# Two-layer graph attention and mean aggregation: a later place for the joined sums, and another order of work where the mean begins

### What does this kernel compute?

```python
# x: (8192, 64) f32; adj: (8192, 8192) int32, symmetric, with values 0 and 1
h = relu(layernorm(x))
outs = [h]
for i in range(2):                       # the two attention layers
    Wh = outs[-1] @ W[i]
    e = leaky_relu(u[:, None] + v[None, :] + c)      # u, v, c from Wh, lin_w, lin_b, attn
    att = softmax(where(adj > 0, e, -9e15), axis=1)
    outs.append(0.2 * h + 0.8 * elu(att @ Wh))
x = x + concat(outs) @ mlp_w + mlp_b
h = relu(layernorm(x))
a = (adj == 1)
x1 = a @ h / a.sum(1)                    # "the mean"
out = x + concat([x1, h]) @ weight + bias
```

### What does the change do?

In the first layer's loop `take_joined` is issued behind the first conversion of its chunk, and PE's transpose of codes in that chunk (r = 2) comes behind the second unit. In the second layer's last three chunks `degree_weights` and `split_y(0..4)` are placed a chunk earlier or so, and one more of them is done there. Where the mean begins, the order of mask halves, rows and products is another one, on all three engines; `sums_out` and `row_scales` are cut into their on and off parts. No operation of the arithmetic is added or dropped; `split_y(4)` does on DVE alone what `scaled_y(4)`, `cast_y(4)` and `low_y(4)` did on DVE and ACT.

```diff
@@ -651,7 +651,7 @@
                                          pb[:, :].rearrange("p (t s c) -> p t s c", s=2, c=C)[:, :, 0, :], ACT.Copy, scale=winv).then_inc(q_out, 1)
 
                 def cast_y(c):
-                    act.wait_ge(ys_a, c - 3)
+                    act.wait_ge(ys_a, c - 4)
                     nc.scalar.activation(wf16[:, grp(c), 0:C], yb, ACT.Copy).then_inc(ys_h, 1)
 
                 def high_last_h3(e):
@@ -665,13 +665,12 @@
                     nc.scalar.activation(hcat[0][:, :, 0:C], hb[(NG + e) % 2][:, :, :], ACT.Copy, scale=hq[:, 1, 0:1]).then_inc(hi2_r, 1)
 
                 take_last_h3(5)
-                cast_y(4)
                 take_y(5, 0, tpb)
+                high_last_h3(6)
                 take_y(5, 1, tpb)
+                take_last_h3(6)
                 cast_y(5)
                 row_exp(2 * NG - 1)
-                high_last_h3(6)
-                take_last_h3(6)
                 high_last_h2(7)
                 take_y(6, 0, tpb)
                 take_y(6, 1, bank[6])
@@ -1056,7 +1055,7 @@
                     ec.sync()
                     nc.vector.tensor_tensor(av[:, :, 0:C], tpb[:, :].rearrange("p (t c) -> p t c", c=C), bb[:, :, 0:C], ALU.add).then_inc(mn_r, 1)
 
-                def sums_out(E):
+                def on_sums_out(E):
                     l, e = E // NG, E % NG
                     ec.sync()
                     if E <= NG:
@@ -1066,23 +1065,36 @@
                         dve.wait_ge(on_sum, 4 * E + i + 1)
                         nc.vector.tensor_reduce(rsum[:, 2 * i:2 * i + 2, 0, :], bank[i][:, 0:2 * WC].rearrange(
                             "p (t j c) -> p t c j", t=2, j=3), AX.X, ALU.add).then_inc(on_out[l], 1)
+
+                def off_sums_out(E):
+                    l, e = E // NG, E % NG
                     for i in range(3):
                         nt = min(3, IT - 3 * i)
                         dve.wait_ge(off_sum, 3 * E + i + 1)
                         nc.vector.tensor_reduce(rsum[:, 3 * i:3 * i + nt, 1, :], bank[4 + i][:, 0:nt * WF].rearrange(
                             "p (t j c) -> p t c j", t=nt, j=2), AX.X, ALU.add).then_inc(off_out[l], 1)
 
-                def row_scales(E):
+                def on_scales(E):
                     l, e = E // NG, E % NG
-                    f = rowf[:, grp(e), :]
-                    n_on, n_off = (IT * e + 4, IT * e + 3) if l == 0 else (4 * (e + 1), 3 * (e + 1))
-                    dve.wait_ge(on_out[l], n_on)
-                    dve.wait_ge(off_out[l], n_off)
+                    dve.wait_ge(on_out[l], IT * e + 4 if l == 0 else 4 * (e + 1))
                     if e == 0:
                         dve.wait_ge(w_on, (l + 1) * NCH)
                     ec.sync()
-                    ec.mark(nc.vector.tensor_tensor(av[:, :, :], rsum[:, :, 0, :], f[:, :, 0:1].to_broadcast([P, IT, CE]), ALU.mult))
-                    ec.mark(nc.vector.tensor_tensor(bb[:, :, :], rsum[:, :, 1, :], f[:, :, 1:2].to_broadcast([P, IT, CE]), ALU.mult))
+                    ec.mark(nc.vector.tensor_tensor(av[:, :, :], rsum[:, :, 0, :], rowf[:, grp(e), 0:1].to_broadcast([P, IT, CE]), ALU.mult))
+
+                def off_scales(E):
+                    l, e = E // NG, E % NG
+                    dve.wait_ge(off_out[l], IT * e + 3 if l == 0 else 3 * (e + 1))
+                    ec.sync()
+                    ec.mark(nc.vector.tensor_tensor(bb[:, :, :], rsum[:, :, 1, :], rowf[:, grp(e), 1:2].to_broadcast([P, IT, CE]), ALU.mult))
+
+                def sums_out(E):
+                    on_sums_out(E)
+                    off_sums_out(E)
+
+                def row_scales(E):
+                    on_scales(E)
+                    off_scales(E)
 
                 def lonely(E):
                     ec.sync()
@@ -1201,12 +1213,12 @@
                     on_mask(0, n, 0)
                     on_mask(0, n, 1)
                     off_mask(0, n, 0)
-                    if g > 0 and r == 2:
-                        take_joined(g - 1)
                     if n + 1 < NCH:
                         split_rest(0, n + 1)
                     if ahead:
                         convert(n + 3, 0)
+                    if g > 0 and r == 2:
+                        take_joined(g - 1)
                     off_mask(0, n, 1)
                     if g > 0 and r == 1:
                         weight_sums(g - 1)
@@ -1246,8 +1258,10 @@
                 on_mask(1, 0, 1)
                 off_mask(1, 0, 0)
                 off_mask(1, 0, 1)
-                sums_out(e)
-                row_scales(e)
+                on_sums_out(e)
+                on_scales(e)
+                off_sums_out(e)
+                off_scales(e)
                 lonely_add(e)
                 lonely(e)
                 lonely_mean(e)
@@ -1417,7 +1431,7 @@
                     nc.vector.tensor_tensor(yb, hw[:, grp(c), 0:C], wide(ymul[:, grp(c)]), ALU.mult).then_inc(ys_a, 1)
 
                 def low_y(c):
-                    dve.wait_ge(ys_h, c - 3)
+                    dve.wait_ge(ys_h, c - 4)
                     nc.vector.tensor_tensor(wf16[:, grp(c), C:2 * C], yb, wf16[:, grp(c), 0:C], ALU.subtract).then_inc(w_y, 1)
 
                 for n in range(NT):
@@ -1514,15 +1528,16 @@
                             normal_2(g - 2)
                         if r == 4:
                             high_3(g - 2)
-                    if n == NT - 2:
-                        old_x(7)
-                    if n == NT - 2:
+                    if n == NT - 3:
                         degree_weights()
                         split_y(0)
                         split_y(1)
-                    if n == NT - 1:
+                    if n == NT - 2:
+                        old_x(7)
                         split_y(2)
                         split_y(3)
+                    if n == NT - 1:
+                        split_y(4)
 
                 def mix(i):
                     M = 2 * NT + i - NX
@@ -1557,67 +1572,68 @@
                         mix(i + 1)
 
                 pick_half(0)
+                pick_half(1)
+                squared(6)
+                variances(6)
                 sums_out(NG + 7)
-                pick_half(1)
+                pick_half(2)
                 row_scales(NG + 7)
-                scaled_y(4)
                 x_and_y(5, 0, tpb)
+                pick_half(3)
                 lonely_add(NG + 7)
-                low_y(4)
-                pick_half(2)
                 lonely(NG + 7)
-                squared(6)
+                roots(6)
+                pick_half(4)
+                normal_2(6)
                 x_and_y(5, 1, tpb)
                 lonely_mean(NG + 7)
-                pick_half(3)
-                variances(6)
+                pick_half(5)
+                low_3(6)
+                lonely_add(NG + 7)
+                denominators(NG + 7)
+                pick_half(6)
                 scaled_y(5)
-                lonely_add(NG + 7)
-                pick_half(4)
+                attend(NG + 7)
+                pick_half(7)
                 low_y(5)
-                roots(6)
-                denominators(NG + 7)
-                pick_half(5)
-                attend(NG + 7)
-                normal_2(6)
-                pick_half(6)
-                low_3(6)
+                pick_half(8)
                 elu(NG + 7)
                 residual(NG + 7)
-                pick_half(7)
+                pick_half(9)
                 x_and_y(6, 0, tpb)
                 x_and_y(6, 1, bank[6])
                 low_2(7)
-                pick_half(8)
                 scaled_y(6)
-                pick_half(9)
+                pick_half(10)
                 low_y(6)
+                pick_half(11)
+                base(5)
+                pick_half(12)
+                base(6)
                 new_x(7)
                 means(7)
-                pick_half(10)
                 centred(7)
                 squared(7)
-                pick_half(11)
+                pick_half(13)
                 variances(7)
                 roots(7)
-                pick_half(12)
+                pick_half(14)
                 normal_2(7)
-                pick_half(13)
+                pick_half(15)
                 low_3(7)
-                pick_half(14)
-                pick_half(15)
                 pick_half(16)
                 pick_half(17)
+                pick_half(18)
                 x_and_y(7, 0, tpb)
                 x_and_y(7, 1, bank[6])
-                pick_half(18)
+                pick_half(19)
                 scaled_y(7)
-                pick_half(19)
+                pick_half(20)
                 low_y(7)
-                for s in range(20, 24):
-                    pick_half(s)
-                    if s > 20:
-                        base(s - 16)
+                pick_half(21)
+                base(7)
+                pick_half(22)
+                pick_half(23)
 
                 def mean_sums(g):
                     b = fin[g % 2]
@@ -1860,9 +1876,9 @@
```

(10 more changed lines are left out.)

### Where does the old version spend its time?

The page is one execution under the profiler, slowest core; times in us unless marked ns, Lnnn a source line. Parts: engine busy times, 40 slices in busy tenths (PEclk is TensorE's granted clock), DMA queues, the critical chain, the costliest instruction groups (busy, mean ns, idle before and its releaser), DMA issues. The chain is left out here.

```text
span 1728.6 us, 50394 instructions
## 1 busy us (share of the span) xinstructions
PE 1557.8 (90%) x21853; PEld 1507.8 (87%) x21853; DVE 1509.0 (87%) x2448; ACT 1298.6 (75%) x1488; POOL 81.7 (5%) x118
## 2 busy tenths in 40 slices
PE   2477898989898988889789999999999999899999
PEld 2377888888798888888789999999999999799999
DVE  7899999999999999999799877879688788866665
ACT  3777899999899898998689999999999996200000
POOL 1100000101010010101000000000000000000000
PEclk9589999999999999999889999999999999999999
DMA  7988999999999999997121212122121211023231
GB/s 272 358 311 311 379 383 399 355 411 384 411 368 402 383 388 410 366 408 276 56 51 44 62 39 62 39 69 62 39 63 38 63 33 50 2 78 91 86 94 45
DMA packets 112397, 351.82 MB, mean 204 GB/s; under 512 B 8720, under 2 KB 16944, under 8 KB 112176
## 3 DMA queue, kind: packets, MB, share of 16 engines
q1 hardware_dynamic: 88736, 300.07, 45.9%
q0 software_dynamic: 8960, 29.43, 6.0%
q10 hardware_dynamic: 14480, 19.11, 3.0%
HBM read 321.26 MB, written 27.33 MB: 202 GB/s over the span
## 5 line engine op out<-in xcount | busy, mean ns | idle before, releaser
L505 ACT ACTIVATE region<-ub,bigv 128x1024 uint8<-128x1024 f32 x1024 | 1096.2, 1150 | 28.7 <-PE bank L1750 11.3
L1744 PE MATMUL bank<-wsplit,region 128*128 128x195 bf16 x8192 | 786.9, 250 | 33.5 <-DVE region L977 29.4
L1744 PEld LDWEIGHTS bank<-wsplit,region 128*128 128x128 fp8e3 x8192 | 695.4, 99 | 48.7 <-DVE region L977 23.7
L1750 PE MATMUL bank<-wsplit,region 128*128 128x130 f16 x8192 | 558.0, 221 | 39.9 <-DVE region L987 38.8
L1750 PEld LDWEIGHTS bank<-wsplit,region 128*128 128x128 fp8e3 x8192 | 503.4, 98 | 56.9 <-DVE region L987 53.1
L987 DVE SCALAR_TENSOR_TENSOR region<-region 128x512 uint32<-128x512 uint32 x512 | 338.8, 681 | 9.2 <-PE bank L1750 8.4
L977 DVE SCALAR_TENSOR_TENSOR region<-region 128x512 uint32<-128x512 uint32 x512 | 334.3, 682 | 8.3 <-ACT region L505 8.2
L1005 DVE TENSOR_SCALAR region<-region 128x4096 uint8<-128x4096 int32 x128 | 292.2, 2283 | 4.9 <-DMA region<-in_adj 4.7
L1978 PE MATMUL bank<-wsplit,region 128*128 128x129 f16 x4032 | 237.9, 221 | 7.0 <-DVE region L1550 7.0
L1978 PEld LDWEIGHTS bank<-wsplit,region 128*128 128x128 fp8e3 x4032 | 236.2, 98 | 8.0 <-DVE region L1550 8.0
L1550 DVE TENSOR_SCALAR region<-region 128x512 uint32<-128x512 uint32 x256 | 100.9, 424 | 47.9 <-PE bank L1978 43.1
(11 more groups left out here) (240 smaller groups left out, 727.3 us busy)
## 6 DMA issues: line engine op xcount, KB each, us to landing
region<-in_adj SPq DMA_DIRECT2D x128, 2048.0 KB, 11.7
region<-codes_d SPq DMA_DIRECT2D x112, 256.0 KB, 2.6
codes_d<-region ACTq DMA_DIRECT2D x64, 256.0 KB, 6.7
ub<-u_d POOLq DMA_DIRECT2D x16, 512.0 KB, 7.8
hg<-h_d POOLq DMA_DIRECT2D x16, 256.0 KB, 7.1
stg<-m_d POOLq DMA_DIRECT2D x16, 256.0 KB, 4.9
region<-in_x SPq DMA_DIRECT2D x4, 512.0 KB, 6.7
h_d<-wsplit POOLq DMA_DIRECT2D x4, 512.0 KB, 4.3
```

What stands on the lines that cost most here:

```text
L505: last = nc.scalar.activation(sv[:, b, :], ub[G % 2][:, :], ACT.Relu, bias=bigv[l][:, t:t + 1], scale=BIG)
L1744: return nc.tensor.matmul(acc_on[it], columns(onb[U % NS], it, b), wsplit[:, c * TC + 2 * q + b, 0:WC], start=(c == 0 and q == 0 and b == ...
L1750: return nc.tensor.matmul(acc_off[it], columns(offb[U % NO], it, b), woff[:, c * TC + 2 * q + b, WO:WO + WF], start=(c == 0 and q == 0 and ...
```

### How long did it take before?

| what | value |
|---|---|
| time of the profiled execution | 1730.36 us |
| its span | 1728.6 us |
| PE busy / DVE busy / ACT busy, whole span | 1557.8 / 1509.0 / 1298.6 us |
| 300 to 400 us (first layer): PE / DVE / ACT busy, DMA share, GB/s | 91.60 / 97.77 / 92.65 us, 1.00, 387 |
| 1200 to 1300 us (second layer): PE / DVE / ACT busy | 100.00 / 80.36 / 93.83 us |
| 1466.99 to 1515.20 us (the mean begins): PE / DVE busy, granted clock | 40.15 / 37.99 us, 0.96 |
| 1515.2 to 1728.6 us (rest of the mean): PE / DVE busy | 208.90 / 143.81 us |
| one conversion of a half chunk (L1005, DVE) | 2283 ns |
| PE's waits for DVE masks, 190 to 840 us (L987 and L977) | 32.0 + 20.3 us |

### What was predicted before the run?

The prediction took DVE to bound the first layer and PE to set the end from the mean's beginning. It summed 1729.2 - 6 - 5.3 = 1717.9 us and forecast 1718 us, between 1713.5 and 1724.

### Faster or slower?

Faster: a run takes 0.52% less time than it did.

The changed kernel takes 1720.49 us (median of 6 runs, 1718.59 to 1723.83) beside 1729.78 us of the kernel before (6 runs). The ratio is 0.9948, with a 95% interval of 0.9938 to 0.9959, so about 9 us or half a per cent are gained. The profiled execution took 1723.44 us, at a span of 1721.6 us.

The account below looks back on a forecast made before the run.

Parts of the forecast that it names:

- the first term: First layer: a needed conversion fills DVE's 8.4 us of waits for the joined sums; 6 us counted as won.
- the second: Where the mean begins: the new order cuts PE's 7.8 us idle time to about 2.5 us, counted as 5.3 us.
- the step that failed: First layer: the 2.28 us conversion outlasts DVE's longest join wait, 2.1 us, so the wait is filled, not moved.
- The deduction that the prediction made: First layer: DVE runs closer to loads (4.7 us waits) and ACT's sign masks (3.4 us), so 6 of 8.4 us count.
- its way to the other side: First layer: later transpose stalls DVE 2 us in each of seven groups; mean also late, 1745 us; slower given 0.03.
- the other half of that case: Where the mean begins: sums taken later hold up the mean's first products by 2 us.

### Why the prediction came near in the sum and missed in its terms

The forecast was 1718 us (1713.5 to 1724), by its sum 11.3 us under the kernel before: 6 us from the first layer and 5.3 us from the place where the mean begins. Measured are 1720.49 us, 9.3 us under. That the sum came near is luck in good part: the first term brought nothing, and the second was too small.

**The main cause.** The measured gain is the new order of work where the mean begins, with the splitting of the weights moved ahead of it. PE sets the end there; its idle time in that stretch fell from 8.1 to 1.2 us, and the stretch from 44.52 to 35.47 us. With that part of the change alone the kernel took 1719.94 us beside 1727.67 us, 7.7 us faster (ratio 0.9956, 0.9943 to 0.9970). With the first layer's part alone (joined sums behind the conversion, transpose of the codes behind the second unit) it took 1729.2 us beside 1728.75 us, no difference (ratio 1.0005, 0.9995 to 1.0015).

**The first layer: the step that failed.** The prediction filled DVE's 8.4 us of waits for the joined sums with a conversion that is needed anyway, and counted 6 us of it as won; it took DVE's nearness to the loads and to ACT's sign masks for what would eat the rest. The wait did go, 8.4 to 0.3 us. But the change moves PE's transpose in the same chunk behind the second unit as well, and the prediction let that pass into the sum at no cost. ACT copies the transposed codes in the middle of its row of masks, and makes the exponential behind them. Its wait for the transpose grew from 3.7 to 6.0 us, and DVE, which had never waited for the exponential in this layer, waited 14.6 us for it in seven groups. With the joined sums moved and the transpose left in its place the kernel took 1720.98 us beside 1728.75, 7.8 us faster; in the changed kernel, putting the transpose back alone gave 1712.07 us beside 1727.67, 15.6 us faster, and the wait at the ELU fell to 1.6 us. So the later joined sums are worth 7.8 us (6.7 to 11.4 by the interval), more than forecast, and the later transpose takes all of it back. The deduction that the prediction made is seen in part: with the joined sums moved alone DVE's waits for sign masks went from 3.4 to 6.0 us, those for loads from 4.7 to 4.3 us.

The prediction had seen this danger only as its way to the other side: the later transpose would hold back the codes and DVE would stall about 2 us in each of seven groups beyond the waits of before. The stall came at just that size, 14.6 us over seven groups, mostly 2.1 us each. What it missed is the place, the exponential behind the copy and not the codes themselves, and that the stall replaces the win and does not stand on top of the old waits: the other half of that case, late first products of the mean, did not come at all. It was a matter of reading ACT's row beside DVE's: ACT was already idle 3.7 us at that copy in the kernel before, so its exponential hung on the transpose, and in the kernel before the ELU (327.74 us in one group) came only 1.9 us after the exponential's end (325.84 us). DVE arriving 2 us earlier, and the transpose a unit (2.3 us) later, are together 2.4 us more than that slack; the stall was 2.1 us. Either alone nearly fits into it: with the early transpose kept, DVE waited 1.6 us for the exponentials in all seven groups together, and with the joined sums kept early 3.2 us.

The Trainium skill ("Trainium Architecture — The Big Picture", section "Inside one NeuronCore") says that each engine has its own instruction stream and that the engines synchronize only through semaphores. The trace of the changed kernel agrees: ACT's copy, blocked for 5.99 us, held up the masks and the exponential written behind it, though by their rows they read other tiles than the transposed codes.

**The mean's beginning: the mechanism right, the term too small.** The forecast counted 5.3 us, 7.8 us of PE's idle time less 2.5 us that would remain, mostly at the square roots of group 7. What remained is 1.16 us, 0.37 of it at those roots. The stretch gained 9.05 us, 3.8 more than forecast. Of these, 1.3 us are idle time that was expected to remain and did not. The lead that DVE has from splitting the weights earlier has a large part in that: with the new order kept and all the splits in the second layer's last two chunks, the stretch took 39.54 us, 4.1 us longer, 2.50 us of it PE's wait for the last sums and 1.36 us a lower clock behind that wait.

Another 1.7 us are idle time of the old order that the rows of the one execution did not show. There 64 matmuls took 5.48 us at a granted clock of 0.69, which the prediction left out as something that may or may not come back. In another execution of the same order (the kernel with the first layer's part alone) they took 4.04 us at full clock, and PE then waited longer for the next mask. First PE's row behind the 5.48 us in the kernel before, then the rows of that run:

```profile
1506.43 5.75 PE L1978 MATMUL bank<-wsplit,region 128*128 128x129 f16 x96 [0.28 <-DVE region L1550]
```

```profile
1471.64 2.02 PE L1978 MATMUL bank<-wsplit,region 128*128 128x129 f16 x32
...
1501.62 4.04 PE L1978 MATMUL bank<-wsplit,region 128*128 128x129 f16 x64 [1.90 <-DVE region L1550]
1507.39 5.75 PE L1978 MATMUL bank<-wsplit,region 128*128 128x129 f16 x96 [1.73 <-DVE region L1550]
...
1516.18 3.99 PE L1978 MATMUL bank<-wsplit,region 128*128 128x129 f16 x66
```

Before: 5.48 us of work and 0.28 us of wait; here: 4.04 and 1.73. The sum is the same 5.8 us, and so is the whole stretch: 44.52 us before, 44.54 us here (1471.64 to 1516.18). The slow clock cost nothing there, as PE had to wait for DVE's next mask either way; it hid 1.5 us of a wait that the new order then filled. The idle time to be won was 9.5 us, not 7.8 (1.76, 1.58, 0.98, 1.58, 1.90 and 1.73 us in that run).

What stays open: 0.7 us of the stretch's gain are in no wait, and where they come from is not known. And the mean's part gained 7.7 us by the medians and 9.05 us by its stretch of the trace; the interval of the ratio (5.2 to 9.9 us) holds both.

### What carries over to other kernels?

When a wait of the busiest engine is filled by moving work, look up every other edge that the same edit moves and follow it on the third engine: each engine works in its own order, so an operation that is made to wait delays all that is written behind it, and what counts is the slack at the next meeting point (here 1.9 us, against 2 us of earlier arrival and 2.3 us of later release). Try the halves of such a change apart; here one call moved by itself gave 7.8 us, and with its companion nothing. And count a wait together with the work ahead of it: a stretch at a low clock in front of a wait may only be hiding more of that wait.

### What did the runs show of the hardware that was not expected?

The same order of instructions, with waits that differ by 0.01 us, did not always bring TensorE's clock down. In the kernel before, behind waits of 1.57 and 1.90 us, the granted clock was 0.50 of full speed, the 1.2 GHz level, from 1502 to 1504 us; in the run of the first layer's part alone, behind waits of 1.58 and 1.90 us at the same place, it stayed at 1.00. In the kernel before the fall came after PE was back at work: from 1500.7 to 1502 us the clock was still 1.00, and from 1498 to 1500.6 us PE had been busy for 0.77 of 2.60 us. The windows of the two (busy time of PE, PEld, DVE, ACT and POOL with counts, granted clock, DMA share, GB/s), first the kernel before:

```profile
1502.00:1504.00 2.00, 2.00 (x23) 2.00 (x21) 1.93 (x7) 0.00 (x0) 0.00 (x0) 0.50 0.01 4
```

```profile
1503.00:1505.00 2.00, 2.00 (x36) 1.86 (x34) 1.92 (x7) 0.00 (x0) 0.00 (x0) 1.00 0.01 4
```

23 matmuls against 36 in 2 us. The Trainium skill ("TensorE: Matmul & The Clock Gate", section "What's actually happening") says that "the default state is throttled, and activity releases the throttle". The kernel before agrees in that the clock fell behind waits and came back while PE worked on without one: 0.64 from 1504 to 1506 us, and 1.00 again from 1506 us. The other run shows that nearly the same work and waits, over the 30 us ahead of that place, can also leave the clock at full speed.
